# Quarters of d added on GpSimd, and layer 0 kept together: a change to a CIN and tower kernel

## The chip, the core and the metric

The kernel runs on one core of one Trainium2 chip. The metric is the time of one execution on the device in microseconds. TensorE (PE in the profile), VectorE (DVE), ScalarE (ACT), GpSimd (POOL) and the queue of SyncE (SP) run side by side and meet at semaphores only.

## The reference

1024 samples have 32 fields each; a field of a sample is a row of 16 floats from a table. Three layers of a compressed interaction network run on these embeddings, each followed by a sum over the embedding's index d, and the three sums with 16 dense inputs go through a tower of three matrix products.

```python
e = stack([tbl_f[ids[:, f]] for f in range(32)], axis=1)       # (1024, 32, 16)
xk = e
for W in (W0, W1, W2):                                          # 64 maps each
    xk = relu(einsum('bmd,bhd,mhk->bkd', e, xk, W))
    outs.append(sum(xk, axis=2))
h = concatenate([*outs, dense_ctx], axis=1)                     # 208 wide
y = relu(relu(h @ W_top1 + b_top1) @ W_top2 + b_top2) @ W_top3
```

## The kernel before

The batch is cut into 16 periods q of 64 samples (`PERIODS`, `BT`), and a period's 64 x 16 pairs of sample and d are 1024 columns, handled in two halves of 512, one sub-batch s each. The outer loop of TensorE, VectorE and ScalarE runs over 32 slots j (`SUBS`). Slot j works on two streams at once: layer 1 of sub-batch j + 1 and layer 2 of sub-batch j - 1.

**VectorE** makes in each slot 8 products of 128 x 2048 (`outer`, L408): fields from SBUF times the layer's input, which lies in PSUM (x1a, x1b for layer 1, x2a, x2b for layer 2). They come in four pairs, one pair for each `(half, u)`, layer 2's product first. A ring of 5 buffers (`RING`) holds them, so a product waits until TensorE has used the one five before it (`s_used`, L405), and the first one of a half waits for ScalarE's input (`s_x1`, `s_x2`). In odd slots VectorE also sums over d what is left of a finished layer: `sum12` after product 5 (layers 0 and 1) and `sum3` after product 6 (layer 2), both a TENSOR_REDUCE in L412.

**TensorE** multiplies each pair by the weights (`outer(j, half, u)`, L485, 16 recorded matmuls of 128x512; slots alternate between acca and accb). Between these it does, by tables that are written out by hand, the other work of its in-order queue: `SUM0` says after which pair the five products of layer 0 are multiplied (`layer0(k, q)`, L461, 4 matmuls each, into acc0), `FIELDS_AT` when a period's gathered rows are transposed (`turn_fields(q)`, L455), and `TOWER_AT` when a stage of the tower runs (L524 to L537). In slot 31 only layer 2 is left and `outer_alone` (L504) does one product at a time.

**ScalarE** applies ReLU and moves results out of PSUM: the inputs x1a, x1b, x2a, x2b (`input1`, `input2`), the finished layers by d (`z1`, `z2`, `z3`, L597, into zin12 and zin3), the turned fields (`fields_out`, L580), and the tower's stages. Its order is the program's. Before a slot it does x2b and x1b, z2, z3, in odd slots z1, then the next x2a, `fields_out` and x1a. SP then lists the fields in DRAM and reads mates and rows back, 2 MB a transfer.

**GpSimd** makes one loop per period q: 16 indirect gathers for q + 1 (L313), `halve(q)` between them, and the five layer-0 products of q (`product0`, L326). `halve(q)` waits for z1, z2 and z3 of period p = q - 2 and adds the upper 8 values of d to the lower 8, in place (L331), so VectorE sums 8 values. The last sums (p = 14 and 15 of `sum12`, p = 13 to 15 of `sum3`) are not halved, and VectorE sums 16. The gathers come in stretches of 5, 5 and 6; the second stretch waits for the third pair of slot 2q - 4, the third for the first pair of slot 2q - 3, and `halve` comes between them:

```python
for n, (first, count) in enumerate(STRETCHES):
    if n > 0:
        pool.wait_ge(s_used, pairs_of(2 * q - 4, 1, 0) if n == 1 else pairs_of(2 * q - 3, 0, 0))
    gather(q + 1, first, count)
    if n == 1:
        halve(q)
```

In steady work slots 2q - 4 and 2q - 3 go with loop q of GpSimd. The fields of q are turned in slot 2q - 4, its layer 0 is done in slot 2q - 2, and its first layer-1 product, which reads x1a, is the second product of slot 2q - 1.

Of the kernel before, what the change touches and what calls it, by code (L numbers as in the profile page):

```python
# [19 lines left out]
def cin_tower_kernel(nc, dense_t, ids, table, first_row, w_top1, b_top1, w_top2, b_top2, w_top3,  # L20
# [25 lines left out]
    BT = BATCH // PERIODS  # L46
# [3 lines left out]
    DH = EMB // 2  # L50
    QUAD = P // FIELDS
    EMBS = 2
# [6 lines left out]
    L0 = len(LAYER0_TILES)  # L59
# [10 lines left out]
    LAST = PERIODS - 1  # L70
# [29 lines left out]
    def pairs_of(j, half, u):  # L100
        return 2 * UNITS * j + UNITS * half + u + 1
# [7 lines left out]
    FIELDS_AT = {(0, 3): 2}  # L109
    SUM0 = {}  # L110
    for q in range(3, PERIODS):
        FIELDS_AT[2 * q - 4, 0] = q
    for q in range(2, PERIODS):
        SUM0[2 * q - 2, 1] = [(0, q), (1, q), (2, q)]
        SUM0[2 * q - 2, 2] = [(3, q), (4, q)]

    STRETCHES = ((0, 5), (5, 5), (10, 6))


    TOWER = [(0, 4), (4, 4), (8, 4), (12, 2), (14, 2)]  # L120
    TOWER_AT = {(11, 1): (0, 0), (13, 1): (0, 1), (15, 1): (0, 2), (17, 1): (0, 3),
# [3 lines left out]

    def top1_stages(g):
        return 2 if TOWER[g][1] == 4 else 1
# [16 lines left out]
    def wait_for(eng, sem, value):  # L144
        if value > 0:
            eng.wait_ge(sem, value)

    with ExitStack() as ctx:
# [6 lines left out]
        def sem(name):  # L155
            return ctx.enter_context(nc.semaphore(name))
# [49 lines left out]
        s_x1 = [sem(f"s_x1{n}") for n in "ab"]  # L206
        s_x2 = [sem(f"s_x2{n}") for n in "ab"]
        s_z1, s_z2, s_z3 = sem("s_z1"), sem("s_z2"), sem("s_z3")
        s_half12, s_half3 = sem("s_half12"), sem("s_half3")
        s_za, s_zb = sem("s_za"), sem("s_zb")  # L210
        s_tower, s_act, s_y = sem("s_tower"), sem("s_act"), sem("s_y")

# [88 lines left out]
        @block.gpsimd  # L301
        def _(pool):
            nc.gpsimd.memset(ident[:, :], 0.0).then_inc(s_ident0, 1)
            pool.wait_ge(s_ident0, 1)
            nc.gpsimd.affine_select(out=ident[:, :], in_=ident[:, :], compare_op=ALU.not_equal, fill=1.0,
                                    base=0, pattern=[[-1, P]], channel_multiplier=1).then_inc(s_ident, 1)

            def gather(q, first, count):

                if first == 0:  # L310
                    wait_for(pool, s_turned, q - EMBS + 1)
                for j in range(first, first + count):
                    pool.indirect_dma_start(  # L313
                        out=emb[q % EMBS][:, j * EMB:(j + 1) * EMB], out_offset=None, in_=table,
                        in_offset=bass.IndirectOffsetOnAxis(ap=idx[:, q, j:j + 1], axis=0)
                    ).then_inc(s_gather[q % EMBS], 16)

            def product0(q, k):
                t = LAYER0_TILES[k]
                if k == 0:  # L320
                    pool.wait_ge(s_mates, (q + 1) * 16)
                for g, (start, _) in enumerate(GROUPS):
                    if t == start:
                        pool.wait_ge(s_rows[g], q * 16)
                wait_for(pool, s_l0, q * L0 + k - RING0 + 1)
                nc.gpsimd.tensor_tensor(prod0[:, (q * L0 + k) % RING0, :], rows[:, slot(q, t), :], mates[:, :],  # L326
                                        ALU.mult).then_inc(s_prod0p, 1)

            def add_halves(z, done):
                by_d = z.rearrange("k (b d) -> k b d", d=EMB)  # L330
                nc.gpsimd.tensor_tensor(by_d[:, :, 0:DH], by_d[:, :, 0:DH], by_d[:, :, DH:EMB], ALU.add).then_inc(done, 1)  # L331

            def halve(q):

                p = q - 2
                pool.wait_ge(s_z1, p + 1)
                pool.wait_ge(s_z2, 2 * p + 2)
                add_halves(zin12[p % 2][:, :], s_half12)
                if p >= 1:
                    pool.wait_ge(s_z3, 2 * p)  # L340
                    add_halves(zin3, s_half3)

            pool.wait_ge(s_at, 1)
            gather(0, 0, GATHERS)

            pool.wait_ge(s_turned, 1)
            gather(1, 0, GATHERS)
            pool.wait_ge(s_l0, L0)
            gather(2, 0, GATHERS)
            for q in range(2, PERIODS):  # L350
                if q + 1 < PERIODS:
                    for n, (first, count) in enumerate(STRETCHES):
                        if n > 0:
                            pool.wait_ge(s_used, pairs_of(2 * q - 4, 1, 0) if n == 1 else pairs_of(2 * q - 3, 0, 0))
                        gather(q + 1, first, count)
                        if n == 1:
                            halve(q)
                else:
                    halve(q)
                for k in range(L0):  # L360
                    product0(q, k)

        @block.vector
        def _(dve):
# [46 lines left out]
            def sum_d(to, z, count, done):  # L411
                nc.vector.tensor_reduce(to, z[:, :].rearrange("k (b d) -> k b d", d=EMB)[:, :, 0:count],  # L412
                                        mybir.AxisListType.X, ALU.add).then_inc(done, 1)

            def sum12(p):
                if p < PERIODS - 2:
                    dve.wait_ge(s_half12, p + 1)
                else:
                    dve.wait_ge(s_z1, p + 1)
                    dve.wait_ge(s_z2, 2 * p + 2)  # L420
                sum_d(za[:, p * BT:(p + 1) * BT], zin12[p % 2], DH if p < PERIODS - 2 else EMB, s_za)

            def sum3(p):
                if p < PERIODS - 3:
                    dve.wait_ge(s_half3, p + 1)
                else:
                    dve.wait_ge(s_z3, 2 * p + 2)
                sum_d(zb[0:HID, p * BT:(p + 1) * BT], zin3, DH if p < PERIODS - 3 else EMB, s_zb)

            for k in range(L0):  # L430
                product0(0, k)
# [141 lines left out]
        def _(act):  # L573
# [107 lines left out]
            for j in range(1, SUBS):  # L681
                if j >= 2:
                    input2(j - 1, 1)
                    if j < SUBS - 1:
                        input1(j + 1, 1)
                    if j == SUBS - 1:
                        input2(j, 0)
                        input2(j, 1)
                    z2(j)
                    z3(j - 2)  # L690
                    if j % 2 == 1 and j < SUBS - 1:
                        z1(j // 2 + 1)
                if j < SUBS - 1:
                    input2(j, 0)
                if (j, 0) in FIELDS_AT:
                    fields_out(FIELDS_AT[j, 0])
# [55 lines left out]
```

## Time and profile before

| | |
|---|---|
| median of 3 runs (range) | 705.49 us (703.99 to 705.51) |
| the profiled execution, its own time / its span | 705.79 us / 704.0 us |
| busy in that span: PE / DVE / ACT / POOL | 585.0 (83%) / 599.7 (85%) / 355.9 (51%) / 444.5 (63%) us |
| chain that ended last, by engine | DVE 42%, PE 35%, "issue" 16%, ACT 2%, POOL 2% |
| granted clock of TensorE, mean | 0.976 of full speed |

The profile is one execution. The rows of a timeline give start, duration, and in brackets how long the engine had been idle and who released it; an engine's rows can overlap by a little, since each contains the filling and draining of the engine. An x after a row counts merged instructions. Between some 120 and 618 us the timelines repeat with every two slots, which is called a period here.

### The profile page before, as it was taken

Reading aid. Unit: us, or ns where it says so; the run is one execution under the profiler, and the core shown is the slowest. Engines: PE = TensorE matmul, PEld = TensorE weight load, DVE = VectorE, ACT = ScalarE, POOL = GpSimd, SP = SyncE. Lnnn points to the kernel's source line nnn. Section 1 sums busy time; section 2 is a strip of 40 time slices with the busy share of each in tenths; the row PEclk is TensorE's granted clock in tenths of the full one; section 3 lists DMA queues with packets and bytes.
Section 4 is the critical chain, followed back from the end, with each engine's and each line's share of the span. In section 5 each row is a group of like instructions: output and inputs, shape, how many; then the busy total and the mean of one; then the engine's idle time right before and its main releaser. Section 6 shows DMA issues by size and latency. Waiting matters only on the chain.

```text
span 704.0 us, 7657 instructions
## 1 busy us (share of the span) xinstructions
PE 585.0 (83%) x2868; PEld 206.6 (29%) x2868; DVE 599.7 (85%) x332; ACT 355.9 (51%) x582; POOL 444.5 (63%) x359
## 2 busy tenths in 40 slices
PE   0037378989897988999999989899999989899985
PEld 0012122323232322323334323333233323334354
DVE  1047488898989989898989898998989898989972
ACT  0013094464637274756647373837465564726442
POOL 6677618696877869696959777786969690700000
PEclk9998699999999999999999999999999999999999
DMA  5378145907254362718081735436271808000000
GB/s 148 62 274 271 65 119 221 307 15 249 84 161 173 86 248 59 273 31 300 4 295 37 205 127 152 183 76 256 53 278 25 307 4 284 41 1 0 1 1 1
DMA packets 26991, 96.37 MB, mean 137 GB/s; under 512 B 7397, under 2 KB 12394, under 8 KB 22730
## 3 DMA queue, kind: packets, MB, share of 16 engines
q1 hardware_dynamic: 18762, 93.77, 39.7%
q0 software_dynamic: 8192, 2.11, 2.1%
q8 instruction: 23, 0.38, 0.2%
q14 instruction: 14, 0.11, 0.0%
HBM read 80.12 MB, written 15.73 MB: 136 GB/s over the span
## 4 chain that ended last, share of the span: by engine, by line
DVE 42%; PE 35%; issue 16%; ACT 2%; POOL 2%; another core or an unknown queue 2%; DMA 1%; DVEq 0%; ACTq 0%
DVE prod L408 40%; PE acca L485 16%; PE acc L461 10%; PE accb L485 6%; POOL emb L313 2%; ACT x1a L585 1%; DVE zb_yv L412 1%; DVE za L412 1%; PE spread L533 1%; DVEq L405 0%; PE spread L529 0%; DMA emb<-in_table,idx 0%; DMA idx<-in_ids 0%; PE spread L528 0%
## 5 line engine op out<-in xcount | busy, mean ns | idle before, releaser
L313 POOL DMA_INDIRECT emb<-in_table,idx x256 | 246.6, 963 | 105.6 <-issue 68.2
L485 PE MATMUL acca<-prod,w 128*64 128x512 f32 x1024 | 236.4, 605 | 28.8 <-DVE prod L408 27.2
L485 PE MATMUL accb<-prod,w 128*64 128x512 f32 x960 | 223.2, 609 | 37.0 <-DVE prod L408 22.6
L408 DVE TENSOR_TENSOR prod<-rows,x1a 128x2048 f32<-128x2048 f32 x64 | 145.7, 2279 | 30.0 <-ACT x1a L585 27.1
L326 POOL TENSOR_TENSOR prod<-rows,mates 128x1024 f32<-128x1024 f32 x70 | 163.7, 2377 | 1.1 <-issue 0.9
L408 DVE TENSOR_TENSOR prod<-rows,x2b 128x2048 f32<-128x2048 f32 x64 | 145.6, 2276 | 18.9 <-remote 13.1
L408 DVE TENSOR_TENSOR prod<-rows,x2a 128x2048 f32<-128x2048 f32 x64 | 145.4, 2275 | 2.9 <-ACT x2a L585 1.8
L408 DVE TENSOR_TENSOR prod<-rows,x1b 128x2048 f32<-128x2048 f32 x64 | 145.5, 2274 | 0.6 <-PE accb L485 0.6
L485 PEld LDWEIGHTS acca<-prod,w 128*64 128x64 f32 x1024 | 72.0, 139 | 177.8 <-issue 136.1
L485 PEld LDWEIGHTS accb<-prod,w 128*64 128x64 f32 x960 | 67.3, 139 | 186.4 <-issue 132.3
L585 ACT ACTIVATE x1a<-acc 64x512 f32<-64x512 f32 x62 | 35.3, 570 | 166.0 <-PE acc L461 165.3
L461 PE MATMUL acc<-prod,w 128*64 128x512 f32 x320 | 75.3, 603 | 16.5 <-issue 16.5
L591 ACT ACTIVATE x1b<-acc 32x512 f32<-32x512 f32 x124 | 69.9, 564 | 9.5 <-issue 4.4
L331 POOL TENSOR_TENSOR zin<-zin 128x512 f32<-128x512 f32 x14 | 17.5, 1253 | 60.0 <-ACT zin L597 60.0
L591 ACT ACTIVATE x2b<-acca 32x512 f32<-32x512 f32 x64 | 36.0, 563 | 20.3 <-issue 10.1
L393 DVE TENSOR_TENSOR prod<-rows,mates 128x1024 f32<-128x1024 f32 x10 | 11.6, 1220 | 36.9 <-DMA rows<-field_dram 36.9
L580 ACT ACTIVATE zin_field<-spread 32x256 f32<-32x256 f32 x64 | 23.9, 374 | 36.6 <-PE spread L455 36.0
L461 PEld LDWEIGHTS acc<-prod,w 128*64 128x64 f32 x320 | 23.3, 139 | 63.1 <-issue 62.0
L597 ACT ACTIVATE zin<-acc 64x512 f32<-64x512 f32 x32 | 34.1, 1065 | 0.6
L591 ACT ACTIVATE x2b<-accb 32x512 f32<-32x512 f32 x60 | 33.8, 562 | 0.9
L455 PE MATMUL spread<-ident,emb 128*32 128x128 f32 x256 | 11.2, 294 | 26.1 <-DMA emb<-in_table,idx 26.1
L585 ACT ACTIVATE x2a<-acca 64x512 f32<-64x512 f32 x32 | 18.2, 569 | 28.4 <-PE acca L485 27.9
(56 smaller groups left out, 251.7 us busy)
## 6 DMA issues: line engine op xcount, KB each, us to landing
rows<-field_dram SPq DMA_DIRECT2D x30, 2048.0 KB
field_dram<-zin_field SPq DMA_DIRECT2D x32, 256.0 KB
mates<-field_dram SPq DMA_DIRECT2D x16, 512.0 KB
emb<-in_table,idx POOLq DMA_INDIRECT x256
field_dram<-zin_field SPq DMA_DIRECT2D x32, 128.0 KB
field_dram<-zin_field SPq DMA_DIRECT2D x16, 192.0 KB
rows<-field_dram SPq DMA_DIRECT2D x2, 1024.0 KB
rows<-field_dram SPq DMA_DIRECT2D x1, 1536.0 KB
```

Source lines behind the costliest of these rows:

```text
L313: pool.indirect_dma_start(out=emb[q % EMBS][:, j * EMB:(j + 1) * EMB], out_offset=None, in_=table, in_offset=bass.IndirectOffsetOnAxis(ap= ...
L326: nc.gpsimd.tensor_tensor(prod0[:, (q * L0 + k) % RING0, :], rows[:, slot(q, t), :], mates[:, :], ALU.mult).then_inc(s_prod0p, 1)
L331: nc.gpsimd.tensor_tensor(by_d[:, :, 0:DH], by_d[:, :, 0:DH], by_d[:, :, DH:EMB], ALU.add).then_inc(done, 1)
L393: nc.vector.tensor_tensor(prod0[:, (q * L0 + k) % RING0, :], rows[:, slot(q, t), :], mates[:, :], ALU.mult).then_inc(s_prod0v, 1)
L408: nc.vector.tensor_tensor(prod[:, n % RING, :, :], rows[:, at:at + QUADS, c * HALF:(c + 1) * HALF], xs, ALU.mult).then_inc(s_prod, 1)
L412: nc.vector.tensor_reduce(to, z[:, :].rearrange("k (b d) -> k b d", d=EMB)[:, :, 0:count], mybir.AxisListType.X, ALU.add).then_inc(done, 1)
L461: mm = nc.tensor.matmul(to[c * HID:(c + 1) * HID, :], w, operand[:, c * HALF:(c + 1) * HALF], start=first, stop=last)
L485: mm = nc.tensor.matmul(acc[j % 2][side * HID:(side + 1) * HID, :], (w1 if layer == 1 else w2)[:, step, :], prod[:, (made(layer, s, half, ...
L580: last = nc.scalar.activation(by_d[:, d, :, :, :], turned[d * FIELDS:(d + 1) * FIELDS, :, :, :], ACT.Copy)
L585: last = nc.scalar.activation(to[h * HID:(h + 1) * HID, :], src, ACT.Relu)
L591: last = nc.scalar.activation(to[block * FIELDS:(block + 1) * FIELDS, :], src[of:of + FIELDS, :], ACT.Relu)
L597: return nc.scalar.activation(by_d[:, c * count:(c + 1) * count, :], src.rearrange("k (d b) -> k d b", b=BT), ACT.Relu)
```

## The change

Four things. `add_halves` becomes two additions, the second of which waits for the first (`s_eight`) and adds values 4 to 7 of d to 0 to 3, so that VectorE's sums read 4 values. `halve` now also serves the last periods, so only the last `sum3` reads 16. All five products of layer 0 are multiplied after the second pair of slot 2q - 2 (before: three after the second and two after the third). `turn_fields(q)` moves from after the first pair of slot 2q - 4 to after the last pair of slot 2q - 5, and `fields_out` on ScalarE from after x2a to before it. The gathers' waits are put elsewhere, and three early ones are added for periods 2 and 3. Two tower stages of group 3 move from (30, 3) and (31, 0) to (31, 1) and (31, 3).

```diff
-        FIELDS_AT[2 * q - 4, 0] = q
+        FIELDS_AT[2 * q - 5, 3] = q
     for q in range(2, PERIODS):
-        SUM0[2 * q - 2, 1] = [(0, q), (1, q), (2, q)]
-        SUM0[2 * q - 2, 2] = [(3, q), (4, q)]
-    STRETCHES = ((0, 5), (5, 5), (10, 6))
+        SUM0[2 * q - 2, 1] = [(k, q) for k in range(L0)]
+    def stretches(q):
+        if q < 2:
+            return [(0, GATHERS, 0)]
+        if q == 2:
+            return [(0, 9, 0), (9, 4, pairs_of(0, 0, 0)), (13, 3, pairs_of(0, 0, 1))]
+        if q == 3:
+            return [(0, 5, pairs_of(0, 1, 0)), (5, 5, pairs_of(0, 1, 1)), (10, 6, 0)]
+        return [(0, 5, 0), (5, 5, pairs_of(2 * q - 6, 0, 1)), (10, 6, 0)]
...
-                (30, 1): (3, 0), (30, 3): (3, 1), (31, 0): (3, 2)}
+                (30, 1): (3, 0), (31, 1): (3, 1), (31, 3): (3, 2)}
...
+            def gather(q, halved=None):
+                if q < PERIODS:
                     wait_for(pool, s_turned, q - EMBS + 1)
+                for n, (first, count, pairs) in enumerate(stretches(q)):
+                    if n == 2 and halved is not None:
+                        halve(halved)
+                    if q < PERIODS:
+                        wait_for(pool, s_used, pairs)
+                        for j in range(first, first + count):
+                            pool.indirect_dma_start(
...
-            def add_halves(z, done):
+            def add_halves(z, n, done):
                 by_d = z.rearrange("k (b d) -> k b d", d=EMB)
-                nc.gpsimd.tensor_tensor(by_d[:, :, 0:DH], by_d[:, :, 0:DH], by_d[:, :, DH:EMB], ALU.add).then_inc(done, 1)
+                nc.gpsimd.tensor_tensor(by_d[:, :, 0:DH], by_d[:, :, 0:DH], by_d[:, :, DH:EMB], ALU.add).then_inc(s_eight, 1)
+                pool.wait_ge(s_eight, n)
+                nc.gpsimd.tensor_tensor(by_d[:, :, 0:QUAD], by_d[:, :, 0:QUAD], by_d[:, :, QUAD:DH], ALU.add).then_inc(done, 1)
...
             for q in range(2, PERIODS):
...
+                gather(q + 1, q)
                 for k in range(L0):
                     product0(q, k)
+            halve(PERIODS)
+            halve(PERIODS + 1)
...
-                sum_d(za[:, p * BT:(p + 1) * BT], zin12[p % 2], DH if p < PERIODS - 2 else EMB, s_za)
+                sum_d(za[:, p * BT:(p + 1) * BT], zin12[p % 2], QUAD, s_za)
...
-                sum_d(zb[0:HID, p * BT:(p + 1) * BT], zin3, DH if p < PERIODS - 3 else EMB, s_zb)
+                sum_d(zb[0:HID, p * BT:(p + 1) * BT], zin3, QUAD if p < LAST else EMB, s_zb)
...
+                    if (j - 1, 3) in FIELDS_AT:
+                        fields_out(FIELDS_AT[j - 1, 3])
```

## Rows read from the trace of the kernel before

**Rows 1.** First and last of thirteen periods: us, then PE, PEld, DVE, ACT, POOL busy.
```profile
120.40:158.64 38.24, 33.69 (x164) 10.69 (x165) 36.45 (x19) 20.97 (x34) 30.04 (x25) 1.00 0.47 153
...
579.60:617.82 38.22, 34.94 (x156) 11.69 (x156) 36.43 (x19) 22.10 (x36) 15.84 (x8) 1.00 0.44 150
```

**Rows 2.** The waits, whole execution: total us, times, longest us.
```profile
DVE prod L408 <- ACT x1a L585: 27.1, 14, 3.4
...
POOL ident L305 <- POOL ident L303: 0.2, 1, 0.2
```

**Rows 3.** Timeline of DVE: start us, us, engine line op.
```profile
358.94 2.27 DVE L408 TENSOR_TENSOR prod<-rows,x2a 128x2048 f32<-128x2048 f32 x1
363.00 2.29 DVE L408 TENSOR_TENSOR prod<-rows,x1a 128x2048 f32<-128x2048 f32 x1 [1.79 <-ACT x1a L585]
...
374.00 0.68 DVE L412 TENSOR_REDUCE za<-zin 128x64 f32<-128x512 f32 x1
```

**Rows 4.** Timeline of PE, slots 14 and 15.
```profile
345.88 3.65 PE L485 MATMUL acca<-prod,w 128*64 128x512 f32 x16 [0.74 <-DVE prod L408]
349.47 0.68 PE L455 MATMUL spread<-ident,emb 128*32 128x128 f32 x16
350.28 3.65 PE L485 MATMUL acca<-prod,w 128*64 128x512 f32 x16
353.76 2.75 PE L461 MATMUL acc<-prod,w 128*64 128x512 f32 x12
356.34 3.60 PE L485 MATMUL acca<-prod,w 128*64 128x512 f32 x16
359.77 1.89 PE L461 MATMUL acc<-prod,w 128*64 128x512 f32 x8
...
373.32 3.72 PE L533 MATMUL spread<-h,t 128*128 128x256 f32 x16
```

**Rows 5.** Timeline of ACT, slot 15.
```profile
367.46 1.05 ACT L597 ACTIVATE zin<-acca 64x512 f32<-64x512 f32 x1
```

**Rows 6.** Groups of instructions by shape: busy us, mean ns.
```profile
L331 POOL TENSOR_TENSOR zin<-zin 128x512 f32<-128x512 f32 x14 | 17.5, 1253 | 60.0 <-ACT zin L597 60.0
...
L412 DVE TENSOR_REDUCE za<-zin 128x64 f32<-128x512 f32 x14 | 9.5, 679 | 0.0
...
L412 DVE TENSOR_REDUCE za<-zin 128x64 f32<-128x1024 f32 x2 | 2.4, 1212 | 0.0
```

**Rows 7.** Timeline of POOL, one loop of GpSimd.
```profile
352.14 0.98 POOL L313 DMA_INDIRECT emb<-in_table,idx  x1 [0.16 <-issue]
...
360.23 0.94 POOL L313 DMA_INDIRECT emb<-in_table,idx  x1 [2.11 <-PE acca L485]
...
368.65 1.25 POOL L331 TENSOR_TENSOR zin<-zin 128x512 f32<-128x512 f32 x1 [2.50 <-ACT zin L597]
...
378.52 11.70 POOL L326 TENSOR_TENSOR prod<-rows,mates 128x1024 f32<-128x1024 f32 x5
390.37 0.98 POOL L313 DMA_INDIRECT emb<-in_table,idx  x1 [0.15 <-issue]
```

**Rows 8.** Timeline of PE, slots 29 to 31.
```profile
632.91 3.65 PE L485 MATMUL accb<-prod,w 128*64 128x512 f32 x16 [0.28 <-DVE prod L408]
...
669.84 2.05 PE L533 MATMUL spread<-h,t 128*128 128x128 f32 x16
675.00 1.95 PE L504 MATMUL accb<-prod,w 128*64 128x256 f32 x16 [3.12 <-ACT x2b L591]
...
690.47 1.95 PE L504 MATMUL acc<-prod,w 128*64 128x256 f32 x16 [1.37 <-DVE prod L408]
```

**Rows 9.** Timeline of ACT, between slots 30 and 31.
```profile
671.93 0.62 ACT L659 ACTIVATE h<-spread,b 128x128 f32<-128x128 f32 x2 [7.86 <-PE spread L533]
```

**Rows 10.** The chain that ended last, its start: start us, us, what.
```profile
22.65 2.23 DMA emb<-in_table,idx
...
68.38 10.91 another core or an unknown queue
```

More of the change, by code:

```diff
@@ L208, in cin_tower_kernel @@
         s_z1, s_z2, s_z3 = sem("s_z1"), sem("s_z2"), sem("s_z3")
-        s_half12, s_half3 = sem("s_half12"), sem("s_half3")
+        s_eight, s_half12, s_half3 = sem("s_eight"), sem("s_half12"), sem("s_half3")
         s_za, s_zb = sem("s_za"), sem("s_zb")
@@ L306, in _ @@
                                     base=0, pattern=[[-1, P]], channel_multiplier=1).then_inc(s_ident, 1)
-            def gather(q, first, count):
-                if first == 0:
+            def gather(q, halved=None):
+                if q < PERIODS:
                     wait_for(pool, s_turned, q - EMBS + 1)
[L312 to L316, printed above, removed]
+                for n, (first, count, pairs) in enumerate(stretches(q)):
[5 more added lines that the diff above has]
+                            pool.indirect_dma_start(
+                                out=emb[q % EMBS][:, j * EMB:(j + 1) * EMB], out_offset=None, in_=table,
+                                in_offset=bass.IndirectOffsetOnAxis(ap=idx[:, q, j:j + 1], axis=0)
+                            ).then_inc(s_gather[q % EMBS], 16)
             def product0(q, k):
@@ L337, in halve @@
                 pool.wait_ge(s_z2, 2 * p + 2)
-                add_halves(zin12[p % 2][:, :], s_half12)
+                add_halves(zin12[p % 2][:, :], max(2 * p, 1), s_half12)
                 if p >= 1:
                     pool.wait_ge(s_z3, 2 * p)
-                    add_halves(zin3, s_half3)
+                    add_halves(zin3, 2 * p + 1, s_half3)
             pool.wait_ge(s_at, 1)
-            gather(0, 0, GATHERS)
+            gather(0)
             pool.wait_ge(s_turned, 1)
-            gather(1, 0, GATHERS)
+            gather(1)
             pool.wait_ge(s_l0, L0)
-            gather(2, 0, GATHERS)
+            gather(2)
             for q in range(2, PERIODS):
[L351 to L359, printed above, removed]
+                gather(q + 1, q)
                 for k in range(L0):
                     product0(q, k)
+            halve(PERIODS)
+            halve(PERIODS + 1)
         @block.vector
@@ L415, in sum12 @@
             def sum12(p):
[L416 to L420, printed above, removed]
-                sum_d(za[:, p * BT:(p + 1) * BT], zin12[p % 2], DH if p < PERIODS - 2 else EMB, s_za)
+                dve.wait_ge(s_half12, p + 1)
+                sum_d(za[:, p * BT:(p + 1) * BT], zin12[p % 2], QUAD, s_za)
             def sum3(p):
-                if p < PERIODS - 3:
+                if p < LAST:
                     dve.wait_ge(s_half3, p + 1)
@@ L694, in _ @@
                     input2(j, 0)
-                if (j, 0) in FIELDS_AT:
-                    fields_out(FIELDS_AT[j, 0])
                 if j < SUBS - 2:
```

## The prediction, made before the changed kernel was run

> **What bounds the kernel now.** The page's busy times (in the table above) come first: PE and DVE are both busy five sixths of the span, so neither alone explains it, and the question is who waits for whom once per period. The windows by stretch show thirteen like periods of 38.22 us [rows 1]: DVE is busy 36.4 of it, PE 34 to 35, GpSimd 30 (the last of them has no gathers). The waits name one large regular stall of DVE: 27.1 us for x1a, 14 times, 1.79 each in steady work [rows 2, 3]. The timelines of slots 14 and 15 show where it comes from. PE does the second pair, three products of layer 0, the third pair, the last two products of layer 0, and is done with layer 0 at 359.77 + 1.89 = 361.66 [rows 4]. ScalarE then needs its x1a, and DVE starts at 363.00 [rows 3]. DVE's pitch is 2.20 us a product (five from 363.00 to 374.00 [rows 3]), so after the product of 358.94 it could have started at 361.14: the stall costs 1.86 us. The rest of the period is DVE's own work. GpSimd has room, as it waits 2.11 and 2.50 us in a loop [rows 7], and DVE's chain is what counts.
>
> **Layer 0 kept together.** The same matmuls run in another order. The first part takes 2.58 us (353.76 to 356.34) for 12 of 20 matmuls, so the other 8 take 1.72, and layer 0 would be done at 358.06; with ScalarE's two operations, as long as before, x1a could free DVE at 359.4 in place of 363.00. But the third pair is late by the same 1.72 us: it runs from 358.06 to 358.06 + 3.60 = 361.66 [rows 4]. DVE's product at 361.14 writes the ring buffer that the third pair reads (the third pair's first product is the one five before it), so it now waits for s_used until some 361.72. So the stall isn't removed. It falls from 1.86 to 0.58, a gain of 1.28 us a period. The fourth pair still ends at 365.1, since the sum of PE's work is the same, and what hangs on it (the next z2) isn't late.
>
> **turn_fields and fields_out moved.** The 0.68 us of the transposes now lie before the slot's first pair, where PE was idle 0.74 us waiting for DVE [rows 4]. They cost nothing while that gap is there. Without it, the 0.7 us would go into the first pair only, since PE waits for DVE again before the second pair (the turn ends at 350.15, the pair starts at 350.28). On ScalarE fields_out now delays the next x2a by its four small operations, but x2a is read in the next slot only, by the product of 358.94. SP's list and its rows start about 2.8 us earlier in the period. In the list of waits neither DVE nor GpSimd waits for rows or mates after the start, so nothing is won by that.
>
> **Quarters of d.** VectorE's sums read 256 elements instead of 512. The two shapes in the trace are 679 ns for 512 and 1212 ns for 1024 [rows 6], 1.04 ns an element, so each sum is shorter by 0.27 us, two a period: 0.53 us off DVE's chain. GpSimd pays with two more additions of 256 elements. No such row exists. From 1253 ns at 512 [rows 6] and 11.70/5 = 2.34 us at 1024 [rows 7] a line gives 0.71 us; the bounds are 0.63 (half of 1253) and 1.25 (no shorter than the one that it follows). I take 0.71, the line through two sizes. Each also waits for the addition before it; the one such wait in the trace, memset to select, was 0.2 us [rows 2], bounds 0 and 0.3. So GpSimd gets 2 x 0.91 = 1.8 us a loop (1.3 to 3.1).
>
> The Trainium skill speaks against this trade: "GPSIMD Engine Reference", section 4.1, says to keep elementwise additions on VectorE, GpSimd being about 2 times slower for two inputs. Here the trace is even less kind (1.8 us on one engine for 0.53 on the other). What matters is whether GpSimd has the 1.8 us. By that page's 2.6 cycles an element at 1.2 GHz (section 3.1) the 256 elements would be 0.55 us plus dispatch, an estimate from the page, which would leave the sum as it is.
>
> **Does GpSimd become the bound?** Its loop is 38.23 us, 352.14 to 390.37 [rows 7]. Of that 2.11 - 0.30 (the usual gap between gathers) and 2.50 are waiting, so 33.92 are work; with 1.8 it is 35.7. DVE's new period is 38.22 - 1.28 - 0.53 = **36.41 us**, so GpSimd keeps 0.7 us of waiting. The order of the loop checks out too. The second stretch waits for a pair done at 353.8, before it is reached, and no longer waits. z2 comes at 365.2 + 1.05 = 366.25 [rows 5] instead of 368.51, because ScalarE no longer comes late from x1a. Halves from 366.35, then the same six gathers (9.87 us from halves to products [rows 7], plus 1.8), the last gather starting at 377.1 and landing 2.23 us later by the chain's one bare row of it [rows 10]: 379.3. The moved turn wants them at 345.14 + 36.41 = 381.55, so 2.2 us are left where before there were 8. The products end at 389.7, that is 353.3 in the period; the last of layer 0 reads them at 357.2, so 3.9 us are left. DVE's first sum, at about 372.7, finds its quarters at 368.4.
>
> **PE.** Its periods hold up to 8 pairs at 3.43, 4.29 of layer 0, 0.68 of turning and 3.66 of a tower stage (373.32 [rows 4], two periods have one that long), about 36.1, under 36.41. Waits for DVE of about 0.7 us before pairs take up what is late.
>
> **The end.** The thirteen periods begin at 120.4 and end at 617.8, with the second pair of slot 28. From then on PE counts. In slot 29 its first pair waited 0.28 us for DVE [rows 8]; it can now start as soon as the fourth pair of slot 28 is issued, at 632.46 instead of 632.91. From there to the end of slot 30 at 669.84 PE has no gap, so this is a gain of 0.45 only. Then stage (3, 1) ran on PE for 2.05 us, ScalarE waited 7.86 us for it before it could make x2b [rows 8, 9], and slot 31 began at 675.00. With the stage behind the second product, x2b is made in slot 30, and slot 31 begins at 669.39. Its eight products at 1.74 us (1.95 less 0.21 of draining, as 3.65 stands to 3.43 above), the stage of 2.0, stage (3, 2) of 0.5 (a quarter of its matmuls), and 0.2 to drain give 686.1 in place of 690.47 + 1.95 = 692.42 [rows 8]: 6.3 us. The quarters of the last period are done by 679 while z3's data come from a later pair, and they lie beside the products. The sum after the last product and the tower behind it stay as they are.
>
> **The start.** DVE stands 10.91 us from 68.38 for something that the profile can't name [rows 10]. The change holds back three gathers of period 2 and five of period 3 there. The turn that needs the first three stands behind slot 0 and layer 0 of period 1 in PE's queue, later than this stall, so I take no change.
>
> **Sum.** 13 x 1.81 = 23.5, and 6.3, together 29.8: a span of 704.0 - 29.8 = 674.2. The profiled execution was 1.8 us over its span, 0.3 over the median, so the median becomes **675.7 us**.
>
> **Rivals.**
> 1. GpSimd is the bound. For it: only 0.7 us left. If an addition of 256 costs 1.25 and its wait 0.3, the loop is 37.0 us, 0.6 over DVE's. The 2.2 us before the turn and 0.7 of waiting are used up in about five loops, and only then is time lost: 5 to 8 us in all, 681 to 684. Against it: both sizes of the addition scale with their elements. 12 in 100.
> 2. The start's stall shrinks, since fewer gathers run beside the rows. At most that is 10.9 us, 665; half of it gives 670. Or the ring's stall is smaller than 0.58: without it 13 x 0.58 = 7.5 less, 668. For it: the stall begins with rows and gathers in flight. Against it: in steady work both run together without harm. 12 in 100.
> 3. Another wait takes part of the gain, such as x2a behind fields_out, a longer start, or PE's lateness after a long tower stage which reaches the second pair: 0.3 to 1 us a period, 680 to 690. 12 in 100.
> 4. Slower: the gathers land too late for the turn, which now stands in PE's queue before a whole slot. The loop from turn over z2, halves and six gathers back to the turn is 36.41 - 2.2 = 34.2 us. From a landing 2.2 us longer than 2.23 it costs 13 us for each microsecond, and from 4 us longer the period is above 38.22, with the end's 6.3 us on the other side; at 5 us longer, 13 x (39.2 - 38.2) - 6.3 = 7 us slower, 712. Against it: the landing of [rows 10] is what a turn already waited for, and nothing in the change makes it longer. 3 in 100.
>
> My forecast keeps 61 in 100, its own range 672 to 679. The range for 8 in 10 is **667 to 687**. A measurement can tell 0.3% (2.1 us) from no change: faster 0.95, same 0.02, slower 0.03. The last two come from rival 4 and the upper tail of rival 3.
>
> **What would show it.** A period of 36.4 us in the timeline of DVE. The second product of odd slots waiting about 0.5 us for PE (s_used), not for ScalarE. Sums of 0.41 us. On GpSimd, an addition of about 0.7 us after each halving, no wait in the middle stretch, about 0.7 us before the halves. The turn without a wait for gathers. Slot 31 beginning on PE right behind slot 30. I am wrong if PE's turn waits for a DMA, or GpSimd never waits in its loop, or the 10.9 us at the start change.

## The result: slightly slower than before, and the forecast wrong

The changed kernel took 709.7 us (median of 26 executions, 703.1 to 712.64), the kernel before 705.5 in executions on the same chips: a ratio of 1.0051 (95% interval 1.0032 to 1.0069). Forecast were 675.7 us and a range of 667 to 687. The profiled execution was a quick one of its kind, 706.54 us with a span of 704.0, as long as the span of before. Ratios leave out executions more than 1.5% above the fastest of their kernel (four of e7's ten, one of e4's twelve); medians are over all.

Of the page of the profile after, the span and the busy times:

```profile
span 704.0 us, 7693 instructions
...
PE 588.1 (84%) x2868; PEld 207.0 (29%) x2868; DVE 590.0 (84%) x332; ACT 356.4 (51%) x582; POOL 471.2 (67%) x394
```

The same view as [rows 1]. Each window runs from the second product of an odd slot on VectorE to the same product two slots later: the first two periods, two later ones, and the last.

```profile
129.88:168.89 39.01, 35.14 (x162) 11.31 (x164) 35.90 (x18) 20.05 (x32) 30.81 (x25) 0.91 0.40 126
168.89:209.07 40.18, 34.45 (x168) 10.53 (x164) 35.90 (x18) 22.68 (x37) 30.81 (x25) 1.00 0.48 155
288.24:327.24 39.00, 35.96 (x170) 12.54 (x172) 35.90 (x18) 20.86 (x34) 30.82 (x25) 0.96 0.42 134
327.24:367.46 40.22, 36.32 (x176) 11.97 (x172) 35.90 (x19) 23.54 (x39) 30.80 (x25) 1.00 0.49 161
599.28:635.77 36.49, 34.72 (x158) 11.62 (x156) 35.90 (x19) 20.75 (x32) 15.59 (x9) 1.00 0.17 73
```

VectorE is busy 35.90 us in each. Ten of the thirteen periods last 38.9 to 40.2 us, in place of 38.22 before and of 36.41 forecast. The last one, in which GpSimd issues no gathers, has the length that was forecast. The waits, against [rows 2]:

```profile
ACT x1a L589 <- remote: 44.3, 5, 11.5
...
DVE prod L416 <- PE acca L489: 19.5, 11, 4.3
...
DVE prod L416 <- remote: 14.6, 5, 6.1
...
DVE prod L416 <- ACT x1a L589: 5.9, 2, 3.3
...
DVE za L420 <- POOL zin L345: 5.9, 1, 5.9
```

Groups of instructions by shape, against [rows 6]:

```profile
L345 POOL TENSOR_TENSOR zin<-zin 128x256 f32<-128x256 f32 x16 | 11.6, 726 | 1.3
...
L420 DVE TENSOR_REDUCE za<-zin 128x64 f32<-128x256 f32 x16 | 6.6, 412 | 5.9 <-POOL zin L345 5.9
```

The sums and additions cost what was forecast (0.41 and 0.72 us). VectorE's wait for x1a fell from 27.1 us to 5.9; what took its place is a wait for "PE acca" or for "remote", a releaser that the profile can't name. The timeline of PE in one period, against [rows 4]:

```profile
276.45 4.46 PE L465 MATMUL acc<-prod,w 128*64 128x512 f32 x20
280.74 7.04 PE L489 MATMUL acca<-prod,w 128*64 128x512 f32 x32
290.58 5.78 PE L489 MATMUL accb<-prod,w 128*64 128x512 f32 x18 [2.80 <-DVE prod L416]
```

The timeline of DVE beside it, against [rows 3]:

```profile
281.63 2.27 DVE L416 TENSOR_TENSOR prod<-rows,x2a 128x2048 f32<-128x2048 f32 x1
288.24 2.29 DVE L416 TENSOR_TENSOR prod<-rows,x1a 128x2048 f32<-128x2048 f32 x1 [4.33 <-PE acca L489]
```

And that of POOL, against [rows 7]:

```profile
273.80 0.98 POOL L325 DMA_INDIRECT emb<-in_table,idx  x1 [0.16 <-issue]
...
285.09 0.95 POOL L325 DMA_INDIRECT emb<-in_table,idx  x1 [0.30 <-issue]
289.48 1.26 POOL L343 TENSOR_TENSOR zin<-zin 128x512 f32<-128x512 f32 x1 [3.44 <-ACT zin L601]
```

Layer 0 stands together (280.74 - 276.45), and the third and fourth pair run without a gap. The third ends at 280.74 + 3.60 = 284.34, the very wait that the prediction put at 0.58 us. But VectorE starts at 288.24, 3.9 us after the last matmul that it waits for. ScalarE, which waits for the fourth pair, starts at 288.30, 0.5 us after that pair's last matmul. The semaphore records of the trace say why: the third pair's increment of s_used is written at 288.11 and the fourth's, whose matmuls end at 287.78, at 288.27. Elsewhere an increment follows its matmul by 0.02 us. In this stretch GpSimd issues ten gathers in a row, 273.80 to 286.04; both increments come 2.1 to 2.2 us after the last of them. Before the change the middle five waited for the third pair [rows 7], which cut the ten in two.

VectorE's lateness is paid on PE as well: PE stands from 287.8 to 290.6, and in windows behind that gap its granted clock (third figure from the end) falls between the two levels, from 2.4 towards 1.2 GHz:

```profile
287.80:290.50 2.70, 0.00 (x0) 0.00 (x0) 2.26 (x2) 2.15 (x3) 1.02 (x1) 1.00 0.98 388
290.50:293.90 3.40, 3.32 (x10) 1.07 (x12) 3.40 (x3) 3.11 (x4) 3.10 (x5) 0.61 0.30 122
```

### The profile page after: what moved, and what is told of

The parts are those of the page before. It is cut to its first block, busy times and chain, and to the rows that moved or that the text cites. A ratio compares the mean times of both kernels' runs of the same rounds, so it can differ in the third digit from the quotient of the medians.

```text
span 704.0 us, 7693 instructions
## 1 busy us (share of the span) xinstructions
PE 588.1 (84%) x2868; PEld 207.0 (29%) x2868; DVE 590.0 (84%) x332; ACT 356.4 (51%) x582; POOL 471.2 (67%) x394
## 4 chain that ended last, share of the span: by engine, by line
PE 39%; DVE 34%; issue 12%; another core or an unknown queue 5%; DMA 3%; ACT 3%; POOL 2%; SPq 2%; DVEq 0%; ACTq 0%; POOLq 0%
DVE prod L416 33%; PE acca L489 16%; PE accb L489 11%; PE acc L465 5%; PE spread L537 2%; DMA rows<-field_dram 2%; POOL emb L325 2%; SPq L255 1%; PE acc L508 1%; PE accb L508 1%; ACT zin_field L584 1%; DVE zb_yv L420 1%; DMA field_dram<-zin_field 1%; DVE za L420 0%
## 5 line engine op out<-in xcount | busy, mean ns | idle before, releaser
L489 PE MATMUL accb<-prod,w 128*64 128x512 f32 x960 | 229.9, 628 | 53.6 <-DVE prod L416 46.5
L489 PE MATMUL acca<-prod,w 128*64 128x512 f32 x1024 | 231.3, 600 | 14.3 <-DVE prod L416 12.9
L489 PEld LDWEIGHTS accb<-prod,w 128*64 128x64 f32 x960 | 68.2, 143 | 208.1 <-issue 133.4
L343 POOL TENSOR_TENSOR zin<-zin 128x512 f32<-128x512 f32 x16 | 20.1, 1258 | 128.8 <-ACT zin L601 128.8
L465 PE MATMUL acc<-prod,w 128*64 128x512 f32 x320 | 73.2, 603 | 16.2 <-DVE prod L401 16.2
L601 ACT ACTIVATE zin<-acca 64x512 f32<-64x512 f32 x17 | 17.6, 1035 | 26.3 <-remote 11.9
```

What stands on the lines that cost most here:

```text
L465: mm = nc.tensor.matmul(to[c * HID:(c + 1) * HID, :], w, operand[:, c * HALF:(c + 1) * HALF], start=first, stop=last)
L489: mm = nc.tensor.matmul(acc[j % 2][side * HID:(side + 1) * HID, :], (w1 if layer == 1 else w2)[:, step, :], prod[:, (made(layer, s, half, ...
L601: return nc.scalar.activation(by_d[:, c * count:(c + 1) * count, :], src.rearrange("k (d b) -> k d b", b=BT), ACT.Relu)
```

## The experiments

A row of gathers here is a number of gathers on GpSimd with only the usual 0.30 us between them ("the rows" alone are the fields' data, as before). In the expectations theory A says: a long row of gathers, with no break on GpSimd, holds back TensorE's increments, and the waits that the change took from the gathers were such breaks. Its rivals are named in each. Each time is a median, each ratio is against the kernel before on the same chip (its median 705.1 to 705.5).

**e1_waits_back.** The changed kernel with the old waits of the gathers in the steady loop:

```diff
-        return [(0, 5, 0), (5, 5, pairs_of(2 * q - 6, 0, 1)), (10, 6, 0)]
+        return [(0, 5, 0), (5, 5, pairs_of(2 * q - 6, 1, 0)), (10, 6, pairs_of(2 * q - 5, 0, 0))]
```

> The changed kernel with one thing put back: from period 4 on, GpSimd's middle five gathers wait for the third pair of the slot again, and the last six for the first pair of the next slot. Theory A (TensorE's semaphore increments reach the others late while GpSimd issues ten gathers in a row behind the 4 MB of rows): the stall of VectorE's second product in odd slots falls to the 0.6 us of the ring in all periods, periods of 36.4 to 36.8 us, a median of 676 to 684 us. Rival B (TensorE is late because five layer-0 products and two pairs run without a gap, whatever GpSimd does): stalls of 3 to 4 us stay, 703 to 711 us. Rival C (GpSimd's loop is too long): the returned waits make GpSimd later still, over 709 us.

672.39 us, ratio 0.9512 (0.9483 to 0.9541), a little less than theory A's 676 to 684. Two waits in one line are worth 37 us. The timeline of POOL at the end of the first five:

```profile
343.99 0.94 POOL L325 DMA_INDIRECT emb<-in_table,idx  x1 [0.30 <-issue]
346.38 0.94 POOL L325 DMA_INDIRECT emb<-in_table,idx  x1 [1.45 <-PE acca L489]
```

The timeline of DVE in the same kernel:

```profile
346.24 2.29 DVE L416 TENSOR_TENSOR prod<-rows,x1a 128x2048 f32<-128x2048 f32 x1 [0.83 <-PE acca L489]
```

GpSimd stands 1.45 us, VectorE 0.83 in place of 4.3, and the periods are 36.49 to 36.79 us.

**e2_before_no_throttle.** The other side: the kernel before, with the second stretch of gathers waiting one pair earlier and the third for no pair, as in the change:

```diff
-    pool.wait_ge(s_used, pairs_of(2 * q - 4, 1, 0) if n == 1 else pairs_of(2 * q - 3, 0, 0))
+    wait_for(pool, s_used, pairs_of(2 * q - 4, 0, 1) if n == 1 else 0)
```

> The kernel before with only the gathers' waits changed: the middle five wait for the second pair, the last six for no pair. Theory A: late increments of TensorE appear here too, x1a comes later, and the kernel is 8 to 30 us slower than before (713 to 735). Rival B: no effect, 704 to 707, since the waits only held GpSimd idle. Rival C: no effect or up to 1 us faster.

753.88 us, ratio 1.0691 (1.0666 to 1.0716), 48.5 us slower where theory A had 8 to 30. One line of its waits:

```profile
ACT x1a L585 <- remote: 166.6, 12, 14.7
```

So this step alone makes the kernel before slower too, with layer 0 in its old order.

**e3_no_quarters** and **e4_layer0_split**: the changed kernel without the second addition (sums of eight values), and with layer 0 in two parts as before (the edit shown is e4's):

```diff
-        SUM0[2 * q - 2, 1] = [(k, q) for k in range(L0)]
+        SUM0[2 * q - 2, 1] = [(0, q), (1, q), (2, q)]
+        SUM0[2 * q - 2, 2] = [(3, q), (4, q)]
```

> The changed kernel without the second addition: GpSimd adds halves only, VectorE sums 8 values. Theory A: the late increments stay, the time stays within 704 to 716. Rival C (GpSimd's 1.8 us more a loop are the cause): the stalls go, and the period is 37.0 us, 684 to 690.

> The changed kernel with layer 0 split again, three products after the second pair and two after the third. Theory A: the late increments stay and now hit layer 0's last increment and so x1a as well: 705 to 720. Rival B: the third pair is in time again and VectorE waits 1.8 us for x1a as before, with shorter sums and the better end: 691 to 699.

712.12 us (1.0068 to 1.0106) and 703.86 (0.9939 to 0.9991). Neither brings the gain back. e4 lies between its two expectations: with late increments an order that should cost 1.2 us a period was even a little better, so the parts don't add up while this stall is there.

**e5_start_waits_out.** e1 without the waits of the gathers of periods 2 and 3:

```diff
-        if q < 2:
+        if q < 3:
             return [(0, GATHERS, 0)]
-        if q == 2:
-            return [(0, 9, 0), (9, 4, pairs_of(0, 0, 0)), (13, 3, pairs_of(0, 0, 1))]
-        if q == 3:
-            return [(0, 5, pairs_of(0, 1, 0)), (5, 5, pairs_of(0, 1, 1)), (10, 6, 0)]
```

> The kernel of the first experiment (waits back from period 4 on) with the added early waits taken out: all 16 gathers of period 2 in a row, those of period 3 with the waits of steady work. Theory A: the stall at the start is the same effect (16 gathers in a row beside the first full load of rows), so it is back as a stall of about 11 us in slot 0, and the time is 3 to 9 us longer than with the early waits, 675 to 681. Rival: the start is what it is, no difference to 672.4.

679.19 us, ratio 0.9631 (0.9614 to 0.9649), 6.8 over e1. The stall of [rows 10] is back, here in DVE's timeline:

```profile
63.73 2.29 DVE L412 TENSOR_TENSOR prod<-rows,x2b 128x2048 f32<-128x2048 f32 x1 [2.23 <-remote]
...
79.20 2.29 DVE L412 TENSOR_TENSOR prod<-rows,x2b 128x2048 f32<-128x2048 f32 x1 [10.99 <-remote]
```

**e7_short_rows.** Are the rows, which flow at the same time, the cause? The changed kernel loading one tile in four of them from period 3 on (its products read stale rows, so the time alone counts):

```diff
-                spread_rows(q, t, count, s_rows[g])
+                spread_rows(q, t, count if q < BUFFERS else 1, s_rows[g])
```

> The changed kernel, but from period 3 on each of the two loads of rows moves one tile of four (0.5 MB in place of 2 MB), so that the products of these periods read old rows; everything else, the ten gathers in a row too, stays. Theory A, if the rows' traffic is needed: increments of TensorE arrive 0.02 us after its last matmul again, periods of about 36.5 us, 668 to 680. If ten gathers in a row are enough by themselves: stalls of 3 to 4 us stay, 700 to 712.

711.51 us, ratio 1.0041 (1.0014 to 1.0067): no better. The traffic of the rows isn't needed for the effect.

**e8_eight_in_a_row** and **e10_layer0_early.** e1 with eight gathers ahead of the wait and two behind it; and e1 with two of layer 0's tiles in the first part of the slot:

```diff
-        return [(0, 5, 0), (5, 5, pairs_of(2 * q - 6, 1, 0)), (10, 6, pairs_of(2 * q - 5, 0, 0))]
+        return [(0, 8, 0), (8, 2, pairs_of(2 * q - 6, 1, 0)), (10, 6, pairs_of(2 * q - 5, 0, 0))]
```

```diff
-        SUM0[2 * q - 2, 1] = [(k, q) for k in range(L0)]
+        SUM0[2 * q - 2, 0] = [(0, q), (1, q)]
+        SUM0[2 * q - 2, 1] = [(2, q), (3, q), (4, q)]
```

> The kernel of the first experiment with 8 gathers before the wait for the third pair and 2 behind it, instead of 5 and 5. Theory A with a backlog that grows by gathers issued in a row: lags between those of five (0.2 us) and ten (3.8), 1 to 2 us at the third pair in most periods, 676 to 700. If only a wait ahead of the halves counts: 671 to 674.

> The kernel of the first experiment with layer 0 at two places, two products after the first pair and three after the second, so that the third pair ends near 360.6 in the period's frame, before VectorE wants its ring buffer at 361.1. The ring's stall of 0.6 to 0.8 us goes if the increments of TensorE are in time: periods of 35.9 to 36.1 us, bounded by VectorE 35.8, GpSimd 35.7 and TensorE 36.1, 662 to 669. Rival: GpSimd's loop (11 gathers, four additions, five products, and the wait for the third pair) is the bound already, then no change, 671 to 673.

e8: 691.65 us (0.9794 to 0.9835), between rows of five and of ten. e10: 683.79 (0.9653 to 0.9706), a miss, and a telling one. The timeline of POOL in e10:

```profile
191.32 0.98 POOL L326 DMA_INDIRECT emb<-in_table,idx  x1 [0.16 <-issue]
...
197.61 0.94 POOL L326 DMA_INDIRECT emb<-in_table,idx  x1 [0.31 <-PE acca L490]
...
202.60 0.94 POOL L326 DMA_INDIRECT emb<-in_table,idx  x1 [0.30 <-issue]
```

The timeline of DVE in the same kernel:

```profile
205.02 2.29 DVE L417 TENSOR_TENSOR prod<-rows,x1a 128x2048 f32<-128x2048 f32 x1 [2.78 <-PE accb L490]
```

With PE ahead, the third pair is done before GpSimd asks; the wait is there but nobody stands in it (0.31 us, the usual gap), and the two fives are ten in a row. This happened in four periods, and those had stalls of 2.8 to 3.6 us; a fifth had a wait too short to be a break:

```profile
272.95 0.95 POOL L326 DMA_INDIRECT emb<-in_table,idx  x1 [0.78 <-PE acca L490]
```

VectorE then stands 1.93 us at 279.23, for a pair whose matmuls end at 275.59 and whose increment is written at 279.13. The periods of e10 that have no such stall last 35.82 us, about what was expected (35.9).

**e11_pause_no_wait.** A wait on TensorE and a break on GpSimd were still one thing. Here the changed kernel keeps its waits, and only gets two additions on a tile that nobody reads, between the two fives:

```diff
+                    if n == 1 and 3 < q < PERIODS:
+                        for n_add in (2 * q - 7, 2 * q - 6):
+                            pool.wait_ge(s_scratch, n_add)
+                            nc.gpsimd.tensor_tensor(scratch[:, :], scratch[:, :], scratch[:, :], ALU.add).then_inc(s_scratch, 1)
```

> The changed kernel with no wait on TensorE put back; between the first and the second five gathers of a period GpSimd makes two additions of 256 values on a tile that nobody reads (about 1.5 us). Theory A (more than about six gathers in a row hold TensorE's increments back): runs of 5, 5 and 6, so the increments are on time, VectorE's odd second product waits 0.6 to 0.9 us and not 3 to 4, and the period is the larger of 36.5 and GpSimd's 35.7 + 1.5 = 37.2: 676 to 686 us. Rival B (what counts is that the gathers are held until TensorE's third pair is done, not how many follow each other): increments as late as in the changed kernel, 703 to 713 us.

669.88 us (665.84 to 673.98), ratio 0.9506 (0.9476 to 0.9536): 40 us less than the changed kernel, for work added, and 6 us under theory A's range. The timeline of POOL in it:

```profile
263.81 0.94 POOL L331 DMA_INDIRECT emb<-in_table,idx  x1 [0.30 <-issue]
264.77 1.32 POOL L327 TENSOR_TENSOR scratch<-scratch 128x256 f32<-128x256 f32 x2
266.24 0.96 POOL L331 DMA_INDIRECT emb<-in_table,idx  x1
```

The timeline of DVE in the same kernel:

```profile
266.69 2.29 DVE L424 TENSOR_TENSOR prod<-rows,x1a 128x2048 f32<-128x2048 f32 x1 [0.59 <-PE acca L497]
```

A window of one period of it:

```profile
150.90:187.40 36.50, 33.47 (x168) 10.62 (x166) 35.91 (x19) 21.42 (x34) 31.91 (x27) 1.00 0.51 161
```

The stall of the ring is 0.59 us and the period 36.49. No wait of this execution is for "remote". Rival B is out. The pause isn't free, though: GpSimd goes through its loop without waiting and takes 36.75 us (from 258.79 to 295.54), 0.26 more than VectorE's period. It starts with a lead and loses some 2.6 us of it by the last loop, so the time holds here.

**e16_short_pause.** The same place, one addition of 64 values:

```diff
+            def pause():
+                for _ in range(1):
+                    paused[0] += 1
+                    pool.wait_ge(s_scratch, paused[0])
+                    part = scratch[:, 0:64]
+                    nc.gpsimd.tensor_tensor(part, part, part, ALU.add).then_inc(s_scratch, 1)
...
+                    if n == 1 and 3 < q < PERIODS:
+                        pause()
```

> The changed kernel with one addition of 64 values on an unused tile (0.2 to 0.3 us) between the first and the second five gathers of a period, in place of two of 256. Theory A as the traces of the runs so far have it (a held increment is seen 1.2 us or more after the last gather): a break this short releases nothing and counts as ten in a row, 700 to 712 us, VectorE's odd second product waiting 3 to 4 us. Rival D (any other instruction between the gathers resets it): 668 to 680 us.

710.69 us, ratio 1.0057 (1.0031 to 1.0082), no better than the changed kernel. The timeline of POOL:

```profile
281.71 0.31 POOL L324 TENSOR_TENSOR scratch<-scratch 128x64 f32<-128x64 f32 x1
282.18 0.96 POOL L338 DMA_INDIRECT emb<-in_table,idx  x1 [0.16 <-issue]
```

The timeline of DVE in the same kernel:

```profile
290.19 2.29 DVE L430 TENSOR_TENSOR prod<-rows,x1a 128x2048 f32<-128x2048 f32 x1 [4.43 <-PE acca L503]
```

It is not the other instruction but the length of the break that counts: 0.48 us between two gathers is none, 1.48 (e11) is one. No run was made to find where it turns, but three breaks that came about by themselves narrow it. After 0.78 us (e10 above; e3 at 399.51) increments are still 3.5 us late, as in a row of ten; after 1.22 us (e1 at 236.36) VectorE makes its next products without a wait.

**e12_product_between** and **e13_product_between_layer0_early.** A break for nothing: GpSimd's fifth product of layer 0 moved between the fives, and the same with e10's order.

```diff
+                    if n == 1 and carried is not None:
+                        product0(carried, L0 - 1)
...
-                gather(q + 1, q)
-                for k in range(L0):
+                gather(q + 1, q, q - 1 if q > 2 else None)
+                for k in range(L0 if q == LAST else L0 - 1):
```

> The changed kernel with no wait on TensorE put back and no work added: GpSimd's fifth product of layer 0 (2.35 us) is made between the first and the second five gathers of the next period and not right ahead of them. Theory A: runs of 5, 5 and 6 without any idle time of GpSimd, increments on time, period 36.4 to 36.7, 668 to 676 us. Rival B (the wait on TensorE is what counts): 703 to 713 us. Rival C (the mates' load of the next period, which waits for the fifth product, starts 7 us later and delays the rows behind it on the queue of SyncE): over 680 us, with a wait of VectorE or GpSimd for mates or rows.

> The kernel before this one with layer 0 in two parts, two tiles in the first and three in the second stretch of the slot, as in the run of 683.79 us, where the gathers' two stretches merged in four periods because the third pair was done before GpSimd asked. Here the break between the fives doesn't hang on TensorE, so no period should merge: Theory A: no stall of VectorE over 1 us on a late increment, periods of 36.0 to 36.5, 662 to 672 us. Rival: the split itself costs (TensorE's order), 675 to 690 us.

693.54 us (0.9831 to 0.9871) and 697.23 (0.9878 to 0.9939): both missed, for a reason that no expectation had (e12's time lies in rival C's range, but no wait for mates or rows in the loop goes with it). The timeline of PE in e12:

```profile
304.12 3.60 PE L467 MATMUL acc<-prod,w 128*64 128x512 f32 x16
309.59 1.08 PE L467 MATMUL acc<-prod,w 128*64 128x512 f32 x4 [1.86 <-POOL prod L340]
```

The timeline of DVE in the same kernel:

```profile
314.25 2.29 DVE L418 TENSOR_TENSOR prod<-rows,x1a 128x2048 f32<-128x2048 f32 x1 [2.67 <-PE acca L491]
```

PE reads the fifth product at 307.7 and it is done at 309.5, so the third pair is late by its matmuls and not by its increment: 2.1 us a period (38.58 against 36.49). The gathers ran 5, 5 and 6, but the move cost more than a pause.

**e9, e14, e15: what the quarters are worth.** e9 is e1 without the second addition. e14 is the changed kernel with pauses (e16's function, with two additions of 256 values) after every five gathers from period 1 on, and no wait of the gathers on PE's pairs; e15 is e14 without the second addition.

```diff
-        if q < 2:
-            return [(0, GATHERS, 0)]
...
+        return [(0, 5, 0), (5, 5, 0), (10, 6, 0)]
...
-                        wait_for(pool, s_used, pairs)
+                        if q > 0 and (n == 1 or n == 0 and q < 4 or n == 2 and q < 3):
+                            pause()
```

> The kernel with both gathers' waits put back (672.39 us), now without GpSimd's second addition, so VectorE sums eight values of d again. With the runs of gathers short, VectorE's own work is what sets the period, so the quarters should show at full price: 0.53 us in each of 13 periods and one or two sums in the end, 7 to 8 us: 679 to 681 us. Rival: the quarters are worth only the 2.4 us that separated the changed kernel from the same without them, because something other than VectorE's busy time sets the period there too: 674 to 676 us.

> The changed kernel with no wait of GpSimd on TensorE's pairs at all, and a pause of two additions of 256 values on an unused tile (1.3 to 1.5 us) after every five gathers, from the second period's gathers on. Theory A: increments on time in the start too, so slot 3's third pair releases VectorE at 120 to 121 us in every execution (126.4 and 120.7 were seen with waits in place of the pauses), then 36.49 us a period: 662 to 669 us, with a narrower spread than the 666 to 674 of the kernel with pauses in the steady loop alone. Rival: the start depends on TensorE's pairs being waited for, or the pauses make the third period's gathers late: over 670 us.

> The kernel before this one without GpSimd's second addition, VectorE summing eight values of d. With equal starts the period should be 37.02 us in place of 36.49 (0.53 us in each of 12 to 13 periods) and the whole 6 to 8 us longer than the kernel with pauses and quarters. Rival: something in the end or the start gives the 7 us back, difference under 2 us.

e9: 671.23 us (0.9508 to 0.9535), no slower than e1, against both expectations. Its periods are longer, 37.02 us, but its slot 3 began 6 us sooner. In DVE's timelines the second product of slot 3 starts at 120.28 in e9, 120.72 in e11, 126.37 in e1. In e11 GpSimd stood 1.69 us in one of the start's waits and made 7 and 10 gathers; in e1 it found the pair done, made 17 in a row, and period 1's last layer-0 increment came 4.5 us late (matmuls end at 77.80, written at 82.35). But e9 made 17 in a row there too, and its increment was on time (77.81, 77.84). So the length of the row doesn't settle it in the start; what does stays open. e14: 670.34 (0.9469 to 0.9516); e15, with the same start (125.52 and 125.65): 677.01 (0.9587 to 0.9612). That is 6.7 us for the quarters, 0.53 a period as forecast (37.02 - 36.49). e14's start is not faster than with the waits, as hoped: VectorE waits 6.38 us at 75.83 for the rows of period 1, which the pauses themselves made late (SP starts to load them at 65.19, in e11 at 61.02).

**e17_before_start_pauses.** Is the unnamed stall of the start in the kernel before the same thing? Its steady loop is untouched:

```diff
                 for j in range(first, first + count):
+                    if q in (1, 2) and j in (0, 5, 10) or q == 3 and j == 0:
+                        pause()
```

> The kernel before the change with pauses of two additions of 256 values (1.3 to 1.5 us) after every five gathers of the second and third period alone, and ahead of the fourth's; the steady loop untouched. Theory A: the stalls of 10.91 and 2.21 us of VectorE in the start shrink to 3 us or less together, and 8 to 12 us of them reach the end: 693 to 698 us. Rival: the start's stalls are a real wait for data (the order of layer 0), 703 to 707 us.

699.19 us, ratio 0.9922 (0.9907 to 0.9938), 6.0 us less. DVE's timeline in e17, against [rows 10]:

```profile
75.84 6.60 DVE L407 TENSOR_TENSOR prod<-rows,mates 128x1024 f32<-128x1024 f32 x5 [6.52 <-issue]
...
127.27 2.29 DVE L422 TENSOR_TENSOR prod<-rows,x1a 128x2048 f32<-128x2048 f32 x1 [1.79 <-ACT x1a L599]
```

The waits of 2.21 and 10.9 us, and with them every wait for "remote", are gone: yes, it is the same. Half of the gain goes into a new wait that the pauses cause, 6.52 us before 75.84. The profile calls it "issue", but the first rows of period 1 land at 75.77, by the trace's landing records: the pauses among period 1's gathers make them late (SP starts to load them at 65.06, before at 60.29). That is why 8 to 12 us was too much to expect.

## Why the prediction was wrong

**The step that failed** is one clause of "Does GpSimd become the bound?": "The second stretch waits for a pair done at 353.8, before it is reached, and no longer waits." GpSimd did no longer wait, and this was costed at nothing. The wait was a break in the gathers; without it the increment of the third or the fourth pair comes 1.9 to 5.5 us late in each row of ten, VectorE's and ScalarE's waits on them are longer, and PE then starves for products. The price, from the changed kernel to the same with a pause (e11): 39.8 us. The prediction counted whose time a wait costs, and not what it holds apart.

**Layer 0 together: right.** "It falls from 1.86 to 0.58": 0.59 in most periods of e11 and e14 and in the changed kernel's last one, which has no gathers (599.28 to 635.77 is 36.49 us). e9 and e15, without quarters, have 37.02 where before had 38.22: 1.20 of the forecast 1.28.

**Quarters: right.** 0.41 us a sum, 0.72 an addition, 0.07 its wait (0.2 was taken). 0.53 us a period, 6.7 us in all by e14 and e15. GpSimd was no bound (rival 1). Its loop was put at 35.7 us and comes out at 35.56, an estimate: e11's 36.75 less the 1.19 that a break of 1.49 takes beyond the usual 0.30. With the pause it is 0.26 over VectorE's period, and only GpSimd's lead hides that over these few loops.

**The turn: right.** It runs before the slot's first pair, and in the steady loop PE waits for no gather's transfer (rival 4's mechanism). The slower side came true by another.

**The end: nearly.** From VectorE's last stall of this kind to the end of the span it was 704.0 - 630.55 = 73.45 us, and is 704.0 - 635.77 = 68.2: 5.2 of the forecast 6.3. Slot 31 begins at 675.47 without a gap behind slot 30, as described.

**The start: wrong, as rival 2 had it, but by another reason.** In the changed kernel the 10.9 us stall is gone, since the waits in the gathers of periods 2 and 3 break the row (e5 takes them out and has it back). In its place VectorE waits 5.87 us at 96.32 for GpSimd's first halving, and 6.07 us before slot 3's product, behind the loop's first row of ten. That product starts at 129.88, before at 133.14 (120.72 in e11). Fewer gathers beside the rows, as that rival had it, aren't needed: e17 keeps them all and only sets them apart.

**The sum.** The changed kernel from slot 3 to the last period: 505.89 us (129.88 to 635.77) against 497.41 before (133.14 to 630.55), 8.5 lost; start 3.3 and end 5.2 won; so equal spans, in a profiled execution that was 3 us under its median. With e11's pause the same stretches are 474.6 (13 x 36.5; forecast 13 x 36.41), a start of 120.72 and an end of 68.8: 664.1. Once that break is kept, the periods come out as forecast, 22.8 us saved of 23.5, and the end gives 4.7 of 6.3. That e11's time lies in the range, though, and under the forecast is luck in part: its start is 12.4 us shorter than before (133.14 to 120.72), and of that the prediction had nothing.

## What to carry over

A wait on one engine can space out its work for another's sake: before a wait is taken away or met early, look at what then runs without a break, and price it with a run. Where the profile shows engines late by microseconds behind a matmul that has ended, or "remote" as releaser on a single core, put the timeline of GpSimd beside it and count the gathers in a row; here rows of five and six with 1.5 us of other work between them did well, by an instruction and not by a wait that may find its condition met. See too that GpSimd has room for the break: here it had 0.9 us for 1.19.

## What the runs showed that was not expected

- TensorE's semaphore increments come 0.02 us after the matmul outside of rows of gathers. Inside them it depends on how many gathers of the row have been started. Over the steady loops of all kernels but e16, by the recorded increments of pairs and of layer 0 and with breaks under 1 us not counted as breaks: with one to four, all 876 are on time; with five, 5 of 101 are late, with six 32 of 68, with seven 49 of 52, with eight to ten all 83, by 2.0 to 5.2 us (the longest of all, 5.5, is at seven).
- A held increment is mostly written about 1.2 us after the last gather of a row of five (e1), 1.75 after a row of eight (e8), 2.0 to 2.2 after ten (after). So a pair that ends within about a microsecond behind a row of five or six can be late as well, by 0.1 to 1.2 us. That is part of what e1 still waits.
- In the start the same happens with larger numbers (a pair whose matmuls end at 69.89 in the kernel before, its increment written at 79.29, in a row of 21), but not always: in e9, and in the row of 16 of period 1, increments behind the tenth gather are on time.
- Increments of VectorE, ScalarE and GpSimd weren't seen late. What in the chip holds those of TensorE stays open; the runs show that the full traffic of the rows isn't needed for it (e7), nor a wait on TensorE for its cure (e11).
- GpSimd's addition of two fp32 operands: 0.31 us at 64 elements, 0.72 at 256, 1.26 at 512.
- The fastest kernels here, e1, e9, e11 and e14, are 5% faster than the kernel before. e11 and e14 make useless additions; useful work of 1.5 us that isn't needed sooner might do as well (e12's product was needed sooner), but none was run.
